# Padding the 18-word rows of a span table to 20 words in a graph-network kernel

## The diff under test

Each row of the span table has 20 words instead of 18 (80 bytes instead of 72). The words that are read stay where they were within a row; the three words from the 17th on all hold the column, written by one VectorE instruction over a broadcast operand. TensorE still loads 17 words for each span and SyncE one, at `n * WORDS`.

```diff
@@ -330,7 +330,7 @@
 SPAN = 16
-WORDS = SPAN + 2
+WORDS = SPAN + 4
@@ -809,7 +809,8 @@
                 link(dve.tensor_scalar(words[:, SPAN:SPAN + 1], words[:, SPAN:SPAN + 1], float(SPAN), None, ALU.add))
-                link(dve.tensor_scalar(words[:, SPAN + 1:WORDS], here[:, 0:1], float(P), None, ALU.mult))
+                link(dve.tensor_scalar(words[:, SPAN + 1:WORDS], here[:, 0:1].to_broadcast([bk.SPANS, WORDS - SPAN - 1]),
+                                       float(P), None, ALU.mult))
                 dve.tensor_copy(words_i[:, :], words[:, :]).then_inc(net.dve_done.sem, 1)
```

## The computation

```python
edge_index = jnp.stack([src, dst])
h = jnp.maximum(_layernorm(x, axis=-1), 0.0)
x = x + _L0_gnn_ref(h, ..., src, dst, edge_type_32, L0_gnn_rule_ids)
h = jnp.maximum(_layernorm(x, axis=-1), 0.0)
x = x + _L1_gnn_ref(h, src, dst)            # L1 and L2: segment_sum(rows[src], dst) with degree factors
h = jnp.maximum(_layernorm(x, axis=-1), 0.0)
x = x + _L2_gnn_ref(h, edge_index)
h = jnp.maximum(_layernorm(x, axis=-1), 0.0)
x = x + _L3_gnn_ref(h, edge_index, edge_weight1, ...)
return x
```

## Baseline

| what | value |
|---|---|
| time, median of 3 runs (lowest to highest) | 5611.46 us (5608.0 to 5619.65) |
| the profiled execution: its own time, its span | 5602.35 us, 5600.5 us |
| busy over the whole span: PE, VectorE (DVE), ScalarE (ACT), GpSimd (POOL) | 59%, 72%, 37%, 44% |
| stretch of the 88 spans in the profiled execution | 2182 to 2773 us (591 us) |
| busy in that stretch: PE, PE weight loads, DVE, ACT, POOL | 286.58, 193.90, 461.66, 180.63, 0.00 us |
| granted TensorE clock in three parts of that stretch | 0.73, 0.74, 0.74 of full speed |
| DMA share in the same three parts | 0.37, 0.39, 0.39 |

### One profiled run, no edit

How to read it: one execution, slowest core, us unless ns; L and a number is a source line. 1 busy time by engine, 2 the same in 40 slices (tenths; PEclk the granted TensorE clock), 3 DMA queues, 4 the chain that set the end, 5 groups by cost and what they waited for, 6 DMA issues and landing times. The chain is left out here.

```text
span 5600.5 us, 81915 instructions
## 1 busy us (share of the span) xinstructions
PE 3301.4 (59%) x19921; PEld 2752.8 (49%) x19952; DVE 4021.2 (72%) x11972; ACT 2063.0 (37%) x5007; POOL 2479.7 (44%) x2471
## 2 busy tenths in 40 slices
PE   0883555555521872454599566666664566676763
PEld 0332545555521661333399456656553356565652
DVE  5774877777547778777533578778786578778786
ACT  0673444444420001333200145555552145555552
POOL 0003777777730000000000677777750677777750
PEclk6886666666655995777799677777776577777776
DMA  3694555555531651333476466666660566666661
GB/s 107 259 378 172 151 149 151 149 150 148 154 104 32 186 166 66 158 157 161 182 295 250 139 199 201 201 197 201 198 177 26 145 197 199 198 201 199 202 177 38
DMA packets 607880, 955.06 MB, mean 171 GB/s; under 512 B 66168, under 2 KB 403496, under 8 KB 589818
## 3 DMA queue, kind: packets, MB, share of 16 engines
q1 hardware_dynamic: 484370, 625.01, 33.3%
q0 software_dynamic: 118064, 322.86, 20.5%
q10 hardware_dynamic: 5048, 2.49, 0.2%
HBM read 576.77 MB, written 373.33 MB: 170 GB/s over the span
## 5 line engine op out<-in xcount | busy, mean ns | idle before, releaser
L1513 POOL DMA_INDIRECT k_rows<-kv_conv,src_i x1616 | 1627.0, 1007 | 2168.6 <-DVEq L2020 1676.9
L1513 POOL DMA_INDIRECT k_rows<-fused_table,pidx_i x808 | 817.9, 1012 | 283.0 <-issue 165.4
L2055 PE MATMUL pQX<-QX,onehotT 128*128 x3232 | 675.0, 373 | 433.9 <-DVE weight_terms L1917 327.8
L2055 PEld LDWEIGHTS pQX<-QX,onehotT 128*128 128x128 f32 x3232 | 586.8, 268 | 497.3 <-issue 496.0
L2070 PE MATMUL pA<-summands,onehot_sum 128*128 128x136 f32 x3040 | 619.0, 365 | 256.0 <-DVE more_sums L1953 228.6
L1685 PE MATMUL pQX<-QX,onehotT 128*128 x1616 | 447.9, 448 | 460.0 <-DVE rule_scores L1650 446.5
L2120 ACT ACTIVATE away<-iota,dloc 128x128 f32<-128x128 f32 x1616 | 515.9, 390 | 541.7 <-PE pA L2070 533.5
L2070 PEld LDWEIGHTS pA<-summands,onehot_sum 128*128 128x128 f32 x3040 | 539.3, 259 | 313.5 <-DVE summands L1961 160.7
L1916 DVE TENSOR_TENSOR products<-k_rows,pQX 128x512 f32<-128x512 f32 x404 | 275.4, 682 | 489.4 <-DMA k_rows<-kv_conv,src_i 484.8
L1685 PEld LDWEIGHTS pQX<-QX,onehotT 128*128 128x128 f32 x1616 | 372.8, 289 | 482.2 <-issue 482.2
L902 DVE TENSOR_SCALAR onehot_src<-iota_half,bucket_local 128x128 bf16<-128x128 bf16 x1408 | 352.0, 250 | 123.5 <-PE counts_ps L928 117.4
(11 more groups left out here) (502 smaller groups left out, 6417.6 us busy)
## 6 DMA issues: line engine op xcount, KB each, us to landing
second_halves<-k_rows SPq DMA_DIRECT2D x606, 256.0 KB
v_rows_back<-second_halves SPq DMA_DIRECT2D x404, 256.0 KB, 4.0
fused_table<-fused_rows SPq DMA_DIRECT2D x200, 512.0 KB, 5.1
pair_matrices<-counts SPq DMA_DIRECT2D x88, 1024.0 KB, 4.3
pair_counts<-pair_matrices SPq DMA_DIRECT2D x50, 1600.0 KB, 6.2
rows<-second_halves SPq DMA_DIRECT2D x202, 256.0 KB, 2.7
k_rows<-kv_conv,src_i POOLq DMA_INDIRECT x1616
k_rows<-fused_table,pidx_i POOLq DMA_INDIRECT x808
```

Source lines behind the costliest of these rows:

```text
L1513: pool.indirect_dma_start(out=slots[:, g, e, :], out_offset=None, in_=table, in_offset=bass.IndirectOffsetOnAxis(ap=indices[:, k:k + 1], a ...
L2055: ins = pe.matmul(pQX[:, e, 0:D + H], OT[:, (n - 1) % 2, e, :], net.QX[:, bass.ds(t, 1), 0:D + H], start=True, stop=True)
```

## On the chip

The kernel now needs 2.3% less time.

The kernel takes 5482.12 us (median of 4 runs, 5471.55 to 5486.36) where it took 5609.73 us (median of 4 runs, 5602.51 to 5619.65): a ratio of 0.9769, 95% interval 0.9747 to 0.979, or some 128 us. The profiled executions have spans of 5477.8 and 5600.5 us, 122.7 us apart.

A forecast was written before the change was run, and what follows sets the result against it. TensorE's long register loads set the 88 spans' pace; after the change VectorE's 461.66 us of work would be the bound. 112 us of waiting plus 4 us at the end give 5611 - 116 = 5495 us, between 5480 and 5520.

The forecast's parts named there:

- the address: TensorE's register loads per span: 72-byte rows begin on a multiple of 16 bytes only for even spans, so long loads alternate.
- 17 words at 0.262 us: TensorE's long load: 17 words at about 0.262 us each, like SyncE's one-word load; the short one five pieces of about 0.27.
- 116 us less: Whole kernel: 112 us of VectorE's waiting plus 4 us at the end, from 5611 to 5495 us.
- VectorE's 117.4 us of waiting: In the 88 spans, VectorE's wait for TensorE's last product of an earlier span: nearly all goes, say 112 us.
- 4 us behind VectorE's last one-hot: At the stretch's end: the last, odd span's load ends after VectorE's last one-hot, so some 4 us more go.
- leave room: Stores in the spans: each lands in 4.3 us and the next follows, against 5.2 us of VectorE work a span.
- The rival in which each store takes 5.5 us: Stores land later and become the bound: stretch about 484 us, kernel 5515 us; no chance of its own given.
- 3 to 6 us a load: TensorE's path in the spans: some 3 to 6 us go from each of 44 long loads.
- 88 loads of the short kind: With 80-byte rows every row begins on a multiple of 16 bytes, so all 88 TensorE loads should be short.

## Afterwards

### Why the prediction was right, and which terms were off

- **The main cause.** A register load of 17 words took TensorE's sequencer 1.36 us where the row began on a multiple of 16 bytes, and at least 4.03 us where it did not. Rows of 72 bytes put every second row off such a multiple, rows of 80 bytes none. TensorE came late by these loads, and VectorE waited 117.4 us for it; with 80-byte rows it waited no more. The prediction read the address from two loads (1.373 and 4.436 us) and it held. With 80-byte rows shifted by 8 bytes all 88 loads took 4.03 us or more and the kernel 5631.6 us; with the 72-byte rows kept and the load cut at the multiple of 16 it took 5510.1 us, against 5613.5 us before. The Trainium skill, page "Advanced Engine Details and Errata", section "SBUF Cachelines", says that SBUF has lines of 16 bytes and that going to another line at each access costs time; it does not speak of register loads, but the unit agrees with what 72, 76 and 80 bytes show here.
- **Off the address, one word at a time.** The prediction took a long load as 17 words at 0.262 us. Without stretching it is 4.03 us, or 17 at 0.237 us; a short one would be five accesses of 0.27 us, and a cut load of 15 aligned words, 1.57 us at the least, six of 0.26 us. The count of accesses fits all these durations; it was not seen directly. That 17 times 0.262 us met the 4.436 us of the load it was read from is a coincidence: that load ran from 2188.2 to 2192.7 us, into the first store, issued at 2191.2 us, and with stores of a sixteenth the same load took 4.05 us.
- **Where the time lies.** The prediction was 116 us less; the medians are 127.6 us apart and the two traces 122.7. The prediction said that VectorE's 117.4 us of waiting would nearly all go (112 us), since 88 spans of 5.2 us on VectorE would then be the bound. All 117.4 us went. VectorE's busy time also fell, by 3.9 us: each of the 42 waits had broken the overlap of two neighbouring one-hots, which last 0.25 us and follow each other every 0.16 us, and 42 times 0.09 us is 3.8 us. Together VectorE's stretch is 121.3 us shorter. TensorE's products did not bring this: its recorded busy time in the stretch was 286.58 us before, with 30 of 352 zero matmuls missing from the records, and 296.70 us after.
- **The end of the stretch.** The prediction estimated 4 us behind VectorE's last one-hot, where the last span's load still ran. It was 7.2 us. That load ended 5.0 us after VectorE's last one-hot (2766.4 against 2761.35 us) and now ends 1.8 us before it (2642.6 against 2644.46 us). The other 2.2 us are mostly the clearing of the banks, which follows the load: the last span's first product began 2.2 us after the load, and now begins 0.4 us after the last one-hot, because the clearing begins while VectorE still works.
- **The stores.** The prediction's reason that they would leave room (4.3 us to land against 5.2 us of VectorE work) held: they land in 3.9 us (median), and cutting them to a sixteenth left VectorE's stretch at 457.7 us against 457.8. The rival in which each store takes 5.5 us comes to 5517 us by the prediction's own terms (5495 and the 22 us by which 484 exceed 461.66), not 5515.
- **What it missed: how the gain came about.** The prediction took 3 to 6 us a load as the price of the address. The address alone costs 2.7 us (4.03 against 1.36); most of the rest, 2.1 us on average (6.24 against 4.16), was stretching by the 1 MB stores. With 72-byte rows and stores of a sixteenth VectorE waited 29.0 us, not 117.4. So about 88 of the 117 us needed both a long load and full stores, and 29 us came with the long loads and small stores. The sum came out right because it was made of VectorE's measured wait, which held both, and not of the price of a load.
- **Not all loads became short.** The prediction expected 88 loads of the short kind, about 1.37 us. They took 1.37 to 3.06 us, 2.19 on average, because the stores stretch aligned loads too: those of the odd spans fell from 6.24 to 1.92 us, those of the even ones rose from 1.38 to 2.47 us. This cost nothing, since VectorE set the pace, but little was left: where the odd spans' loads were cut in two and all loads added up to 229 us instead of 193, VectorE waited 18.0 us again.
- **Why the stretching sits on a long load behind a short one.** In the kernel before, a long load starts 4.2 us after the short load ahead of it, and there the data of a store begin to move: packets of the stores moved during 4.4 of its 6.24 us on average. Where all loads are long (80-byte rows shifted by 8 bytes), spans come every 6.9 us, and the load starts when the store's data have nearly all gone: packets moved during 0.5 of its 4.1 us. One such load of each kernel, as the profile gives a stretch (its ends and length in us, busy time by engine, granted clock, DMA share, GB/s), the kernel before first:

```profile
2412.00:2419.21 7.21, 0.47 (x4) 0.27 (x2) 7.21 (x46) 2.05 (x4) 0.00 (x0) 0.87 0.66 272
...
2414.87:2418.91 4.04, 1.50 (x14) 1.30 (x12) 2.51 (x16) 2.05 (x4) 0.00 (x0) 0.87 0.01 4
```

The DMA share was 0.66 in the load of 7.20 us and 0.01 in the one of 4.03 us. That is why 88 long loads (5631.6 us) and 66 (5611.6 us, rows of 76 bytes) cost hardly more than 44 (5613.5 us).

### What to carry to other kernels

Begin a table row that a sequencer loads into registers on a multiple of 16 bytes, and pad the row so that the next one does too: padding by 8 bytes gave 128 us over 88 rows. A load's min and max that lie far apart in the profile (1351 and 7405 ns for the same 17 words), with the long ones on every second iteration, are the sign to look for; it can also come from transfers that run during the load. Price such a load where the loop's stores run, and do not scale its cost by the number of long ones: the wait that it causes depends on what the loop's other engines leave it, here 5.2 us of VectorE work a span.

### What was not expected of the hardware

- A register load from SBUF is stretched while the data of full stores move: the same 17 aligned words took 1.36 us with 64 KB stores and 1.37 to 3.06 us (mean 2.19) with 1 MB stores; off a multiple of 16 bytes 4.16 us and 6.24 us on average. Which part of a store does it (the reading of SBUF, the descriptors, the write to DRAM) stays open.
- SyncE's load of one word from the same table took 262 ns at the least and 268 to 270 ns in the median in every kernel, with both sizes of store.
- More words can load faster: 17 aligned words took 1.36 us, 15 aligned words 1.57 us at the least.
